# A drain on GpSimd ahead of every gather of a graph network kernel

### What does this kernel compute?

```python
def sage_conv(x, src, dst, W_l, b_l, W_r, n_nodes):
    msgs = x[src]
    agg = jax.ops.segment_sum(msgs, dst, num_segments=n_nodes)
    cnt = jax.ops.segment_sum(jnp.ones((src.shape[0],), x.dtype), dst, num_segments=n_nodes)
    mean = agg / jnp.maximum(cnt, 1.0)[:, None]
    return mean @ W_l.T + b_l + x @ W_r.T
...
score = (Kh[src] * Qh[dst] * (1.0 / np.sqrt(D)) * Ee).sum(-1)
score = jnp.exp(jnp.clip(score, -5.0, 5.0))
msg = Vh[src] * score[..., None]
wV = jax.ops.segment_sum(msg, dst, num_segments=n)
...
x = _layernorm(x + _L0_gnn_ref(...), axis=-1)
x = _layernorm(x + _L1_gnn_ref(...), axis=-1)
```

### Which lines change?

Each of the five gathers of a group is now preceded by a drain of GpSimd, in all three passes. The gathers of the rare branch `beyond_windows` are as before.

```diff
+                def paced_gather(*what):
+
+                    pool.drain()
+                    row_gather(*what)
+
                 def beyond_windows(T, j):
...
                             for k in range(K):
-                                row_gather(into[:, at % SLOTS, k, 0:width], src_ids[:, at, k:k + 1], p.got[at % SLOTS])
+                                paced_gather(into[:, at % SLOTS, k, 0:width], src_ids[:, at, k:k + 1], p.got[at % SLOTS])
```

### What does the profiler show before the change?

One profiled execution on the slowest core, in us unless ns is written; L12 is line 12 of the kernel. 1 busy time (PEld: TensorE's weight loads), 2 busy tenths in 40 slices (PEclk: granted clock), 3 DMA queues, 4 the chain that ended last, 5 costly groups with the idle time before them and its releaser, 6 DMA issues.

```text
span 13900.0 us, 198796 instructions
## 1 busy us (share of the span) xinstructions
PE 7947.5 (57%) x55262; PEld 7014.6 (50%) x55263; DVE 5002.2 (36%) x11869; ACT 2111.2 (15%) x4676; POOL 7768.0 (56%) x8220
## 2 busy tenths in 40 slices
PE   5656666566665656656655565545555555555554
PEld 4555555555554545555545554444444444454454
DVE  3333333333333233333333333333333334333334
ACT  1111111111111000000000012222222222222222
POOL 5555655555555556555555556555555555555554
PEclk7666676666676666666666675555555555555555
DMA  3222222222222111111111112222222222222221
GB/s 62 55 50 53 53 56 52 50 50 50 49 51 47 43 42 44 42 44 42 42 42 40 39 43 65 60 59 59 59 57 58 57 56 56 55 56 53 54 53 51
DMA packets 861613, 712.24 MB, mean 51 GB/s; under 512 B 474896, under 2 KB 730544, under 8 KB 860544
## 3 DMA queue, kind: packets, MB, share of 16 engines
q0 software_dynamic: 260000, 369.16, 11.7%
q1 hardware_dynamic: 515345, 225.59, 6.8%
q10 hardware_dynamic: 85325, 105.63, 2.2%
HBM read 584.55 MB, written 115.24 MB: 50 GB/s over the span
## 4 chain that ended last, share of the span: by engine, by line
another core or an unknown queue 42%; PE 25%; issue 17%; DVE 7%; ACT 4%; DVEq 3%; ACTq 1%; SPq 0%; DMA 0%; POOL 0%; POOLq 0%
PE ps_kv L727 4%; PE ps_kv L718 3%; PE ps_e L704 3%; PE ps_sum L687 3%; PE ps_sum L889 2%; PE ps_q L687 2%; PE ps_hot L687 2%; PE ps_t L696 1%; ACT node_q L1014 1%; PE ps_kv L736 1%; DVE score L1484 1%; DVE ps_t L1481 1%; DVEq L420 1%; DVE attention_space L1482 1%
## 5 line engine op out<-in xcount | busy, mean ns | idle before, releaser
L591 POOL DMA_INDIRECT kv<-kv_rows,src_ids x3125 | 2955.7, 946 | 2491.8 <-DVE message L1490 1634.1
L591 POOL DMA_INDIRECT kv<-in_x,src_ids x2500 | 2366.3, 947 | 1773.9 <-issue 921.0
L591 POOL DMA_INDIRECT kv<-h_rows,src_ids x2500 | 2367.1, 947 | 1748.1 <-issue 920.3
L889 PE MATMUL ps_sum<-message,node_h 128*128 128x64 f32 x6260 | 1474.1, 422 | 305.9 <-DVE message L1490 293.6
L889 PEld LDWEIGHTS ps_sum<-message,node_h 128*128 128x128 f32 x6260 | 1402.6, 332 | 339.3 <-DVE message L1490 321.0
L718 PE MATMUL ps_kv<-between,hot 128*128 128x490 bf16 x2500 | 910.8, 512 | 923.6 <-ACT node_q L1014 537.4
L687 PE MATMUL ps_sum<-kv,hot 128*128 128x65 f32 x5000 | 941.6, 355 | 240.4 <-issue 201.0
L687 PEld LDWEIGHTS ps_sum<-kv,hot 128*128 128x128 f32 x5000 | 924.5, 277 | 266.5 <-issue 265.6
L687 PE MATMUL ps_hot<-kv 128*128 128x65 f32 x1880 | 412.9, 397 | 1000.3 <-issue 833.8
L718 PEld LDWEIGHTS ps_kv<-between,hot 128*128 128x128 bf16 x2500 | 297.2, 132 | 1259.0 <-issue 1029.7
L687 PEld LDWEIGHTS ps_hot<-kv 128*128 128x128 f32 x1880 | 385.7, 306 | 1075.3 <-issue 1073.2
(11 more groups left out here) (242 smaller groups left out, 11271.8 us busy)
## 6 DMA issues: line engine op xcount, KB each, us to landing
node_q<-in_edge_attr SPq DMA_DIRECT2D x125, 480.0 KB
edge_space<-ee_rows SPq DMA_DIRECT2D x125, 480.0 KB
kv<-kv_rows,src_ids POOLq DMA_INDIRECT x3125
kv<-in_x,src_ids POOLq DMA_INDIRECT x2500
node_q<-in_edge_attr SPq DMA_DIRECT2D x125, 320.0 KB
kv<-h_rows,src_ids POOLq DMA_INDIRECT x2500
edge_space<-ee_rows SPq DMA_DIRECT2D x125, 320.0 KB
ee_rows<-node_q ACTq DMA_DIRECT2D x25, 1440.0 KB
```

The source lines that it names most:

```text
L591: nc.gpsimd.indirect_dma_start(out=into_slot, out_offset=None, in_=table_rows, in_offset=bass.IndirectOffsetOnAxis(ap=ids, axis=0),).then_ ...
L889: mm = nc.tensor.matmul(to, one_hots[:, k, :], messages[:, k, :], start=(k == 0), stop=(k == K - 1))
```

### What were the times without the change?

| what | before |
|---|---|
| time, median of 3 (lowest to highest) | 13935.19 us (13894.96 to 13940.72) |
| profiled execution: its own time, its span | 13901.76 us, 13900.0 us |
| busy: PE, DVE, ACT, POOL | 57%, 36%, 15%, 56% |
| mean busy share of POOL, in tenths, over the whole span | 5 or 6 in nearly every slice |
| gathers: pass 1, pass 2, pass 3 | 2500, 2500, 3125 |
| chain that ended last | another core or an unknown queue 42%, PE 25%, issue 17%, DVE 7%, ACT 4%, POOL 0% |

### Did it help?

Run time went up by 98.2%.

With the drains the kernel takes 27591.42 us (median of 10 runs, 27574.08 to 27634.57) against 13929.13 us before (10 runs, 13894.96 to 13942.87). The ratio is 1.982, with a 95% interval of 1.980 to 1.984. The forecast was 13945 us. The kernel needs almost exactly twice the time, and all three passes are hit about alike.

The account below looks back on a forecast made before the run. GpSimd was taken not to bound any pass; the path ran through TensorE, VectorE, ScalarE and waits of unknown origin. Drains added 0 us there, plus some 10 us for bursts, giving 13945 us, range 13860 to 14260 us.

Parts of the forecast that it names:

- the price of one drain: On GpSimd, all passes: each drain costs at most 0.183 us, 1487 us for 8125, to come out of slot waits.
- The term on the path: On the chain that sets the end: the drains add 0 us, plus some 10 us for bursts of readers catching up.
- the case named for "slower": On GpSimd: a drain holds the sequencer until the gather is done, costing 0.45 us; 1.77 us per gather, 14650 us in all.
- the chance for slower: Whole kernel: chance 0.35 that it gets slower by over 0.3%.
- The slack: GpSimd's time per gather beyond 1.32 us, mostly waits for a free slot: 0.34, 0.30 and 0.42 us in passes 1 to 3.
- The waits for the message in pass 3: GpSimd in pass 3: 1634.1 us of waiting for a free slot for the message alone, within the 0.42 us per gather.
- The ring of fetched rows: Buffer between GpSimd's gathers and their readers: claimed to be nearly always ahead of the readers.
- TensorE's short waits for gathers: TensorE waited for gathers only 24.7 and 10.6 us, taken to show that the gathered rows are nearly always ahead.

### Why was the prediction wrong?

**The main cause.** A drain on GpSimd waits until the gather ahead of it has landed (it ended 0.07 us after the landing in the median), and only then may the next gather start. Each gather so takes 2.48 us (start to landing) + 0.07 us (end of the drain) + 0.72 us (start of the next gather) = 3.27 us in the median, where gathers before started every 1.25 us within a group, while the last packet of the one ahead came only 2.16 us after its start. With the late landings the mean over the three passes is 3.37 us, and the passes together take 27,369 us of the 27,613 us span. With the drains taken out and a semaphore wait for each landing put in their place, the kernel took 27462.2 us beside 14152.6 us of the kernel before on the same chip, so waiting for each landing is enough for the doubling.

**The step that failed: the price of one drain.** The forecast took the only drain of GpSimd in the trace, 0.183 us, as an upper estimate for each new one, 1487 us in all, and let it vanish in GpSimd's free time, so that nothing of it lay on the path that sets the end. That drain stood behind memsets and ended 0.050 us after the last of them. Behind a gather a drain takes 2.754 us. The 0.183 us was no upper bound, because the price of a drain is not its own: with two in a row the second took 0.041 us. What a drain costs is what is still under way ahead of it, and that was not in the row used. The term on the path, put at 0 us, came out at 13,662 us.

**The bound of the gather was read from the wrong number.** Even the case named for "slower" let the drain wait "for the gather to be entirely done" and put that at 0.45 us, a figure worked out from no row, for 14650 us in all. It counted the gather as its 0.947 us of busy time. The busy time is GpSimd's part alone; the landing comes 2.48 us after the start. That a drain keeps GpSimd's sequencer from preparing the next gather was right in kind: the next gather starts 0.72 us after the end of the drain, where the gap between two gathers was 0.30 us. The direction of that case was right and its size far too small: the chance for slower stood at 0.35, and 27591 us lay far outside the range of 13860 to 14260 us.

**The slack was there, and a little larger than forecast.** The forecast took 1.32 us of GpSimd's time for each gather, of 1.66, 1.62 and 1.74 us in the three passes, so that 0.34, 0.30 and 0.42 us were free. Its 1.32 us held a mean gap of 0.37 us. Of the 7282 gaps in that mean, 103 are over 1 us and make 499 us together; the usual gap is 0.30 us. At the 1.25 us between gathers of a group, 0.41, 0.37 and 0.49 us were free. The waits for the message in pass 3 say so too: 1634.1 us for 3125 gathers are 0.52 us each, more than the 0.42 us that they were to be a part of. One drain for each group of five gathers makes one step in five 3.52 us in the mean instead of 1.25 us, 0.45 us for each gather, and that kernel took 14054 us beside 14152.6 us of before: about as much as fits. A drain ahead of every gather adds 3.37 - 1.25 = 2.12 us to each, some five times the slack, and what lies above the slack comes through in full.

**The ring of fetched rows was full, as said, but the row on it was weaker than it looked.** The forecast rested on TensorE's short waits for gathers, 24.7 and 10.6 us. The trace of before holds records of only 1,921 of the 8,000 updates of one of the gathers' semaphores, the trace after of all 8,000, so such sums were too low to prove anything, and "another core or an unknown queue" in its chain may in part be the same gap. What does show it: in pass 3 VectorE began to read a group's rows a median 29.2 us after their last packet before, and 0.43 us after it with the drains. A buffer five groups deep delays the effect of a slower supply and does not pay for it.

**The fixed part of a landing.** The Trainium skill, in the page "DMA: Bandwidth & Descriptors", section "Anatomy of one DMA — SWDGE (gpsimd) path", has a fit of 2.0 us + bytes / 436e3 for one DMA issued from GpSimd, and puts most of the fixed part down to confirming the write. As an estimate from that page a gather of 128 x 256 B takes 2.08 us and one of 128 x 512 B 2.15 us. The trace agrees on the total in kind: 2.45 us to the landing for the smaller gathers and 2.52 us for the larger, in the median. It does not agree on where the fixed part lies: here the first packet of a gather starts 1.66 us after the gather does, the last one ends at 2.15 us and the landing is recorded 0.33 us later, so that at most 0.82 of 2.48 us can be the confirming of the write.

### What carries over to other kernels?

A drain of GpSimd behind gathers costs what is outstanding ahead of it, as a wait for their landing does: price it by the issue-to-landing time of the DMAs on that engine (2.48 us here), not by the duration of a drain elsewhere (0.183 us) or by the engine's busy time (0.947 us). These gathers kept their pace of 1.25 us only by being in flight two at a time; if an order has to be kept, wait once for a batch (here one drain for five gathers cost nothing) and compare the new period with the pace of the consumers. When most records of a semaphore are missing from a trace, judge the fill of a buffer from the starts of producer and consumer instead.

### What was not expected of the hardware?

A drain with nothing outstanding takes 0.041 us, and a semaphore wait that was already met leaves two gathers 1.25 us apart (so in 676 places of the kernel before). Yet after a drain or a wait that really stopped the sequencer the next gather starts 0.72 us later instead of 0.30 us.

In the run with one drain for each group, the sequencer reached the drain at 4000.76 us while the gathers that start at 4001.46, 4002.71 and 4003.96 us were still to be executed: it runs some three gathers ahead, and a drain ahead of every gather takes that away.

TensorE's granted clock was 0.547 in the mean after, at a busy share of 32%, and 0.608 before, at 57%. Its busy time grew from 7947.5 to 8947.3 us for the same matmuls. It is 1% of the chain that ended last, so this cost next to nothing here.

The kernel with one drain for each group is 0.75% faster than the one before, though GpSimd now sets its pace. Against a trace from the same chip of the kernel before with one more wait at its start, passes 1 and 2 are 123 and 168 us longer (4309 and 4251 us beside 4186 and 4083 us, first gather to last) and pass 3 is 305 us shorter (5278 beside 5583 us). Why pass 3 runs faster when its rows come just in time was not tried and stays open.
